# A second mixture of experts, routed instead of dense, in a kernel of six stages

## Chip, cores and metric

The kernel runs on one core of a Trainium2 chip. Its time is the device time in microseconds of one execution; the median of three executions is given. Rows of the profile come from one profiled execution, which has a time of its own.

## The reference, cut

Tokens are 8 x 256 = 2048, each a row x of 128 numbers. Six blocks are added to x in turn: a mixture of the first kind, a linear attention, the first mixture again, a mixture of the second kind, a rotary attention with softmax, the second mixture again. Each block reads a layer norm of x. The second kind is the one that matters:

```
router_probs = softmax(x @ gate_w + gate_b)                    # 8 experts
values, indices = top_k(router_probs, k=2)
values = values / (sum(values) + 1e-9)
h = gelu(einsum('bsd,edi->bsei', x, ew1) + eb1)                # 128 -> 512, all experts
all_outputs = einsum('bsei,eid->bsed', h, ew2) + eb2           # 512 -> 128
moe_out = einsum('bse,bsed->bsd', weights_E, all_outputs)      # two weights per token not 0
return x + mlp(x, sh_w1, sh_b1, sh_w2, sh_b2) + moe_out        # a shared network beside them
```

Its result is halved and added to x. Only two of the eight weights of a token differ from zero. The first kind also picks two of eight experts, has a capacity of 512 slots per expert, and a hidden width of 256.

## The kernel before

The stages are functions called one after the other by `macaron`, with a barrier of all engines between two: `routed_block` (tag m1), `hla_block`, `routed_block` (m2), `mixture_block` with kind "B" (m3), `attention_block`, `mixture_block` (m4). x stays in SBUF as 16 tiles of 128 tokens; NC = 4 is the number of chunks of 512 tokens. Each engine runs its own list in order and waits on semaphores.

`routed_block`, the first kind, is unchanged. It writes the scaled rows to DRAM (`kept_rows`), computes ranks on TensorE with a triangle of ones, builds on DVE and TensorE a table that says for each slot which row belongs in it (`from_row`, `to_row`), and then for eight experts of 512 slots: GpSimd gathers the rows with indirect DMAs of 128 rows (lines 284), TensorE turns them (572), multiplies by the up weights (584) and the down weights (598), ACT and DVE do what lies between, and GpSimd scatters the results to `slot_rows` (292). At the end SP loads `slot_rows` back as Y (274), ACT scales each tile by the token's share (365) and DVE adds it to x (509). All eight experts are gathered ahead of the first scatter. SP loads an expert's weights into one of three buffers `raw` when the down of the expert three before is done (252).

`mixture_block` with kind "B" doesn't route. It runs nine networks (the shared one and eight experts) over all 2048 tokens, in passes over four chunks of 512, with four hidden blocks of 128. To keep fp32 precision each product is three fp32r matmuls: the high parts, and the two cross terms of high and low. Lines 901 to 903 are the up products, 913 to 915 the down products. GpSimd splits the weights (801 to 806) and accumulates results (854); ACT computes the gelu twice (1042, 1043), once kept and once rounded; DVE takes the difference (757) and multiplies by the token's weight, spread over partitions (1201). The middle passes are hardware loops, so an instruction there stands once in the code and runs several times.

`layer_norm` stands at the start of each stage. Its line 128 writes the scaled rows `xr`, which TensorE turns (140).

## Time and profile before

| | us |
|---|---|
| median of three runs | 1384.88 |
| the runs | 1385.62, 1379.04, 1384.88 |
| the profiled execution | 1378.83 |
| its span | 1377.0 |

| stage, from the first step of its norm to the next stage's | us |
|---|---|
| first kind, m2 (483.15 to 617.62) | 134.5 |
| second kind, m3 (617.62 to 870.84) | 253.2 |
| second kind, m4 (1122.21 to the end, 1377.0) | 254.8 |

The page gives busy time per engine. Matmuls overlap, so a sum of their durations is more than the time they take; the starts of a row of them, one after the other, give the pace. The clock share is that of TensorE's full rate: 1.0 is 2.4 GHz, 0.5 is 1.2 GHz. DMA issues are not busy time.

### The profile page before, as it was taken

Reading aid. Unit: us, or ns where it says so; the run is one execution under the profiler, and the core shown is the slowest. Engines: PE = TensorE matmul, PEld = TensorE weight load, DVE = VectorE, ACT = ScalarE, POOL = GpSimd, SP = SyncE. Lnnn points to the kernel's source line nnn. Section 1 sums busy time; section 2 is a strip of 40 time slices with the busy share of each in tenths; the row PEclk is TensorE's granted clock in tenths of the full one; section 3 lists DMA queues with packets and bytes.
Section 4 is the critical chain, followed back from the end, with each engine's and each line's share of the span. In section 5 each row is a group of like instructions: output and inputs, shape, how many; then the busy total and the mean of one; then the engine's idle time right before and its main releaser. Section 6 shows DMA issues by size and latency. Waiting matters only on the chain. (4 is left out here: it accounts for less than half of the span.)

```text
span 1377.0 us, 20243 instructions
## 1 busy us (share of the span) xinstructions
PE 1165.1 (85%) x7090; PEld 858.3 (62%) x7090; DVE 869.8 (63%) x1490; ACT 714.5 (52%) x1251; POOL 390.2 (28%) x368
## 2 busy tenths in 40 slices
PE   5862699999999968607999999569899859999998
PEld 4532477777778845405767777346566537767776
DVE  5423785775748573237789777634655556789786
ACT  2223643434434223236888888213343338888886
POOL 2674200000000017732167444200000030385545
PEclk9886799999999969857999999758999978999999
DMA  5232100000000012220000010100000000000101
GB/s 174 61 96 94 62 1 1 0 0 0 0 0 0 0 66 82 85 90 25 17 24 23 15 31 1 61 0 1 1 2 1 2 31 1 31 17 16 31 16 31
DMA packets 19810, 40.96 MB, mean 30 GB/s; under 512 B 4514, under 2 KB 9414, under 8 KB 19616
## 3 DMA queue, kind: packets, MB, share of 16 engines
q1 hardware_dynamic: 15648, 31.94, 7.0%
q0 software_dynamic: 4096, 8.16, 2.0%
q8 instruction: 38, 0.62, 0.2%
q14 instruction: 28, 0.23, 0.1%
HBM read 30.89 MB, written 9.44 MB: 29 GB/s over the span
## 5 line engine op out<-in xcount | busy, mean ns | idle before, releaser
L757 DVE TENSOR_TENSOR m_hlo<-m_hid,m_hhi 128x512 fp32r<-128x512 f32 x288 | 304.9, 1093 | 88.1 <-ACT m_hhi L1043 86.4
L1042 ACT ACTIVATE m_hid<-PS,m_raw 128x512 f32<-128x512 f32 x288 | 202.9, 705 | 45.6 <-PE PS L903 44.3
L1043 ACT ACTIVATE m_hhi<-PS,m_raw 128x512 fp32r<-128x512 f32 x288 | 204.1, 709 | 0.0
L64 POOL MEMSET m_eps_ln<- 128x1 f32 x4 | 0.4, 98 | 584.8 <-POOLq L1280 325.0
L913 PE MATMUL PS<-m_hhi,m_dnhi 128*128 128x512 f32 x288 | 118.5, 411 | 3.3 <-DVE m_hlo L757 2.8
L140 PE MATMUL PS<-ident,xr 128*128 128x128 f32 x96 | 29.0, 454 | 107.8 <-DVE xr L128 107.8
L901 PE MATMUL PS<-xhi,m_uphi 128*128 128x512 f32 x288 | 118.2, 411 | 1.2 <-ACT m_hhi L1043 0.9
L854 POOL TENSOR_TENSOR m_acc<-m_acc,m_part 128x512 f32<-128x512 f32 x56 | 77.4, 1382 | 131.8 <-DVE m_part L1201 130.9
L903 PE MATMUL PS<-xhi,m_uplo 128*128 128x512 f32 x288 | 114.3, 397 | 0.0
L902 PE MATMUL PS<-xlo,m_uphi 128*128 128x512 f32 x288 | 114.3, 397 | 0.0
L915 PE MATMUL PS<-m_hlo,m_dnhi 128*128 128x512 f32 x288 | 113.9, 395 | 0.0
L914 PE MATMUL PS<-m_hhi,m_dnlo 128*128 128x512 f32 x288 | 113.6, 395 | 0.0
L1365 ACT ACTIVATE h_Ahi<-h_Am 128x512 fp32r<-128x512 f32 x64 | 40.4, 631 | 119.8 <-DVE h_Am L1403 119.8
L1665 ACT ACTIVATE a_PT<-PS 128x768 f32<-128x768 f32 x64 | 51.9, 812 | 97.2 <-PE PS L1892 97.0
L1403 DVE TENSOR_TENSOR h_Am<-PS,tri 128x384 f32<-128x384 f32 x128 | 65.2, 551 | 49.2 <-PE PS L1494 49.2
L1718 DVE TENSOR_REDUCE a_nmax<-PS 128x6 f32<-128x768 f32 x64 | 61.3, 958 | 55.3 <-PE PS L1863 55.3
L140 PEld LDWEIGHTS PS<-ident,xr 128*128 128x128 f32 x96 | 18.0, 195 | 117.5 <-DVE xr L128 101.5
L284 POOL DMA_INDIRECT m_xg<-kept_rows,m_from_row x64 | 64.3, 1005 | 75.0 <-DVE m_from_row L467 56.1
L584 PE MATMUL PS<-m_xe,m_raw 128*128 128x512 f32 x128 | 63.2, 640 | 25.9 <-ACT m_xe L342 25.9
L1403 DVE TENSOR_TENSOR h_Wm<-PS,tri 128x384 f32<-128x384 f32 x128 | 68.9, 554 | 17.4 <-PE PS L1507 17.4
L491 DVE TENSOR_TENSOR m_hid<-m_gate,PS 128x512 f32<-128x512 f32 x32 | 21.7, 687 | 87.6 <-ACT m_gate L350 40.7
L913 PEld LDWEIGHTS PS<-m_hhi,m_dnhi 128*128 128x128 f32 x288 | 54.7, 190 | 27.5 <-DVE m_hlo L757 9.3
(318 smaller groups left out, 2746.0 us busy)
## 6 DMA issues: line engine op xcount, KB each, us to landing
m_raw<-in_mixB SPq DMA_DIRECT2D x18, 516.0 KB, 3.4
m_raw<-in_mixA SPq DMA_DIRECT2D x18, 388.0 KB, 3.4
m_Y<-slot_rows SPq DMA_DIRECT2D x8, 512.0 KB, 5.0
kept_rows<-xr SPq DMA_DIRECT2D x8, 256.0 KB, 2.4
slot_rows<-m_zero SPq DMA_DIRECT2D x4, 512.0 KB, 4.2
x<-in_x SPq DMA_DIRECT2D x4, 256.0 KB, 3.8
m_xg<-kept_rows,m_from_row POOLq DMA_INDIRECT x64, 2.7
slot_rows<-m_ys,m_to_row POOLq DMA_INDIRECT x64, 2.3
```

The lines of the kernel that those rows point to most:

```text
L284: pool.indirect_dma_start(xg[e % GB][:, j, :], None, kept_rows, bass.IndirectOffsetOnAxis(ap=from_row[:, col:col + 1], axis=0), bounds_che ...
L757: engine.tensor_tensor(hlo[k % 2][:, m, :], hid[k % 2][:, m, :], hhi[k % 2][:, m, :].bitcast(F32), ALU.subtract).then_inc(s_lo, 1)
L854: pool.tensor_tensor(acc[:, cols], acc[:, cols], part[k % 2][:], ALU.add).then_inc(s_acc, 1)
L901: pe.matmul(bank, uphi[i][:, w], g["xhi"][:, group(k)], start=True, stop=False)
L902: pe.matmul(bank, uphi[i][:, w], g["xlo"][:, group(k)], start=False, stop=False)
L903: pe.matmul(bank, uplo[i][:, w], g["xhi"][:, group(k)], start=False, stop=True).then_inc(s_ring, 1)
L913: pe.matmul(bank, dnhi[i][:, w], hhi[k % 2][:, f, :], start=f == 0, stop=False)
L914: pe.matmul(bank, dnlo[i][:, w], hhi[k % 2][:, f, :], start=False, stop=False)
L915: ins = pe.matmul(bank, dnhi[i][:, w], hlo[k % 2][:, f, :], start=False, stop=f == nf - 1)
L1042: act.activation(hid[k % 2][:, m, :], src, ACT.Gelu_apprx_tanh, bias=bias)
L1043: act.activation(hhi[k % 2][:, m, :], src, ACT.Gelu_apprx_tanh, bias=bias).then_inc(s_gelu, 1)
L1403: dve.tensor_tensor(dst[u % len(dst)][:, h, :], PS[:, bank + h, 0:BLK], g["tri"][:], ALU.mult).then_inc(done, 1)
```

## The change

`mixture_block` goes, and `shared_block` takes its place in both stages of the second kind. The shared network stays dense over all tokens, in plain fp32. The experts are routed: the 4096 choices are sorted by expert into tiles of 256 slots. An expert's slots begin at a tile's start, so at most 4096/256 + 7 = 23 tiles are needed, and the program always runs 23. Which expert a tile belongs to is known on the chip only: DVE computes a list `eid`, and SP reads tile j's number from it into a register and loads that expert's weights. All 46 gathers stand ahead of all 46 scatters on GpSimd, each tile with buffers of its own. The sorting table has 46 columns, not 32. The matmuls are plain fp32. The bias of the down product comes from one matmul with the tokens' weights. A few constants are loaded behind the weights of the first stage (`load_late`).

```diff
+SLOTS = 256
+TILES = 2 * TOK // SLOTS + NE - 1
+COLS = TILES * SLOTS // P
...
+            if clear:
+                g["load_late"](sp)
...
-def mixture_block(nc, g, tag, kind, weights, out=None):
+def shared_block(nc, g, tag, weights, kept_rows, slot_rows, out=None):
...
         @block.sync
+            sp.wait_ge(s_eid, 1)
+            for j in range(TILES):
+                if j >= RB:
+                    sp.wait_ge(s_down, j - RB + 1)
+                n = sp.value_load(eid[0:1, j:j + 1], min_val=1, max_val=NE)
+                sp.dma_start(raw[j % RB][:], weights[bass.ds(n, 1)].rearrange("a p c -> (a p) c")).then_inc(s_raw[j % RB], 16)
+            sp.wait_ge(s_sc, 16 * 2 * TILES)
+            sp.wait_ge(s_sdown, NC)
...
         @block.gpsimd
+            for j in range(TILES):
+                pool.memset(xg[j][:], 0.0).then_inc(s_blank, 1)
+            pool.wait_ge(s_rows, 16 * NC)
+            pool.wait_ge(s_blank, TILES)
+            pool.wait_ge(s_idx, 4)
+            for j in range(TILES):
+                gather(j)
+            for j in range(TILES):
+                scatter(j)
...
         @block.vector
+            def route_slots():
+                then(dve.tensor_tensor(over[:], count.unsqueeze(2).to_broadcast([P, NE, NE]), steps, ALU.is_gt))
+                then(dve.tensor_reduce(many[:], over[:], AX.X, ALU.add))
+                then(dve.tensor_tensor(tilesum[:], prior, many[:].unsqueeze(1).to_broadcast([P, 2 * NE, NE]), ALU.mult))
+                then(dve.tensor_reduce(upto[:], tilesum[:], AX.X, ALU.add))
...
+            def route_experts():
+                then(dve.tensor_tensor(past[0:1], ends, number, ALU.is_le))
+                then(dve.tensor_reduce(whose[0:1], past[0:1], AX.X, ALU.add))
+                dve.tensor_scalar(eid[0:1], whose[0:1], NE - 1.0, 1.0, ALU.min, ALU.add).then_inc(s_eid, 1)
...
         @block.tensor
+            def up(j):
+                pe.wait_ge(s_xe, j + 1)
+                pe.wait_ge(s_raw[j % RB], 16 * (j // RB + 1))
+                for h in range(2):
+                    pe.wait_ge(s_gelu, SG - 3 + 2 * j + h)
+                    for i in range(2):
+                        f = 2 * h + i
+                        ins = pe.matmul(PS[:, bank(j, h), i * SLOTS:(i + 1) * SLOTS], raw[j % RB][:, f * P:(f + 1) * P],
+                                        xe[j % 2][:], start=True, stop=True)
+                    ins.then_inc(s_ring, 1)
...
+            shared_down(0)
+            shared_down(1)
+            turn_rows(0)
+            turn_rows(1)
+            up(0)
+            for j in range(TILES):
+                if j + 1 < TILES:
+                    up(j + 1)
+                if j + 2 < TILES:
+                    turn_rows(j + 2)
+                down(j)
+                if j < 2:
+                    shared_down(2 + j)
```

TensorE in the stage m3, in a pass over a chunk, before: the up product of one hidden block, the token weights spread to rows (923), then the down product.

```order
L901 MATMUL PS<-xhi,m3_uphi0 128x512
L902 MATMUL PS<-xlo,m3_uphi0 128x512
L903 MATMUL PS<-xhi,m3_uplo0 128x512
L923 MATMUL PS<-wT,m3_pick0 128x512 x2
L913 MATMUL PS<-m3_hhi1,m3_dnhi0 128x512
L914 MATMUL PS<-m3_hhi1,m3_dnlo0 128x512
L915 MATMUL PS<-m3_hlo1,m3_dnhi0 128x512
```

TensorE in the same stage now, in the tile loop: per tile four up matmuls (1076), two transposes (1066) of a later tile, and eight down matmuls (1090) of the tile before.

```order
L1076 MATMUL PS<-m3_xe0,m3_raw1 128x256 x4
L1066 MATMUL PS<-ident,m3_xg5 128x128 x2
L1090 MATMUL PS<-m3_raw0,m3_hid1 128x128 x8
L1076 MATMUL PS<-m3_xe1,m3_raw2 128x256 x4
L1066 MATMUL PS<-ident,m3_xg6 128x128 x2
L1090 MATMUL PS<-m3_raw1,m3_hid0 128x128 x8
```

So the up of tile j + 1 stands between the gelu and the down of tile j, and each up reads the `raw` buffer that the down of three tiles before has left.

SP in the stage m3 before: weights without a condition, then a loop with the network's number in a register.

```order
L763 DMA m3_raw0<-in_mixB 128x1032
L763 DMA m3_raw1<-in_mixB 128x1032
L767 UNCONDITIONAL_BRANCH
L767 ISA
L763 ISA
L763 DMA m3_raw0<-in_mixB 128x1032
```

SP in that stage now: the rows to DRAM, and then 23 times a register's load from `eid`, two bound checks, the address and the transfer.

```order
L761 DMA m3_shared<-in_mixB 128x1032
L765 DMA kept_rows<-xr 128x512 x4
L771 TENSOR_LOAD m3_eid
L771 ISA x2
L772 ISA
L772 DMA m3_raw0<-in_mixB 128x1032
L771 TENSOR_LOAD m3_eid
```

The TENSOR_LOAD is new, and from tile 3 on it is the instruction that waits for the down of three tiles before.

GpSimd in that stage now: after the norm's constants there is no arithmetic, only memsets and indirect DMAs.

```order
L804 MEMSET m_wfull 128x256
L805 CAST tilelanesb<-tilelanes 128x46
L807 MEMSET m_xg 128x256 x23
L791 DMA m_xg<-kept_rows,m_from_row 128x128 x46
L799 DMA slot_rows<-m_ys,m_to_row 4096x128 x46
```

Before, the same stage of GpSimd was splits of weights and accumulations, with no DMA.

## Rows read from the trace of the kernel before

**Rows 1.** The page, part 1: busy time, share, instructions.

```profile
PE 1165.1 (85%) x7090; PEld 858.3 (62%) x7090; DVE 869.8 (63%) x1490; ACT 714.5 (52%) x1251; POOL 390.2 (28%) x368
```

**Rows 2.** Stretches: length, busy per engine, clock share, DMA share, GB/s.

```profile
483.10:617.60 134.50, 78.00 (x369) 51.41 (x369) 54.05 (x147) 40.09 (x85) 67.50 (x75) 0.75 0.25 81
617.60:870.80 253.20, 236.23 (x984) 177.23 (x984) 202.14 (x255) 201.32 (x343) 119.94 (x98) 0.96 0.06 19
1122.20:1377.00 254.80, 236.72 (x984) 177.28 (x984) 199.82 (x239) 201.38 (x343) 119.08 (x97) 0.96 0.07 23
```

**Rows 3.** Groups of 617.6 to 870.8: busy us, mean ns, idle before.

```profile
L913 PE MATMUL PS<-m_hhi,m_dnhi 128*128 128x512 f32 x144 | 59.3, 412 | 1.5 <-DVE m_hlo L757 1.4
...
L914 PE MATMUL PS<-m_hhi,m_dnlo 128*128 128x512 f32 x144 | 56.7, 394 | 0.0
```

**Rows 4.** Timeline of GpSimd, stage m2: start us, duration us, instruction.

```profile
517.11 1.07 POOL L284 DMA_INDIRECT m_xg<-kept_rows,m_from_row  x1 [30.12 <-DVE m_from_row L467]
...
557.62 1.00 POOL L284 DMA_INDIRECT m_xg<-kept_rows,m_from_row  x1 [0.31 <-issue]
...
598.93 0.98 POOL L292 DMA_INDIRECT slot_rows<-m_ys,m_to_row  x1 [0.30 <-issue]
```

**Rows 5.** Timeline of DVE, stage m2 and the start of m3.

```profile
483.15 0.19 DVE L101 TENSOR_TENSOR m_mean<-st 128x16 f32<-128x16 f32 x1 [0.30 <-PEq L1280]
...
487.10 1.12 DVE L128 TENSOR_SCALAR xr<-x,m_mean,m_scl 128x128 f32<-128x128 f32 x4
...
507.24 1.23 DVE L447 TENSOR_TENSOR m_E<-lanesb,m_highb 128x1024 bf16<-128x1024 bf16 x1
...
516.03 0.18 DVE L467 TENSOR_SCALAR m_from_row<-m_to_row 128x32 int32<-128x32 int32 x1
...
617.62 0.19 DVE L101 TENSOR_TENSOR m_mean<-st 128x16 f32<-128x16 f32 x1 [1.63 <-PEq L2077]
...
619.67 9.57 DVE L128 TENSOR_SCALAR xr<-x,m_mean,m_rstd 128x128 f32<-128x128 f32 x12
```

**Rows 6.** Timeline of TensorE in the expert loop of m2; last, a group of ACT's.

```profile
543.22 0.60 PE L572 MATMUL PS<-ident,m_xg 128*128 128x128 f32 x4
543.65 1.95 PE L598 MATMUL PS<-m_raw,m_hid 128*128 128x128 f32 x16
545.44 3.60 PE L584 MATMUL PS<-m_xe,m_raw 128*128 128x512 f32 x8
...
549.31 1.95 PE L598 MATMUL PS<-m_raw,m_hid 128*128 128x128 f32 x16
...
567.38 5.12 PE L584 MATMUL PS<-m_xe,m_raw 128*128 128x512 f32 x8 [10.46 <-ACT m_xe L342]
...
L350 ACT ACTIVATE m_gate<-PS 128x512 f32<-128x512 f32 x16 | 9.4, 597 | 11.2 <-PE PS L584 11.2
```

**Rows 7.** SP: a weight load's issue; loads of both kinds; a scatter.

```profile
551.29 0.33 SPq L252 DMA_DIRECT2D m_raw<-in_mixA  x1
...
DMA to landing us min/median/max: 3.0/3.4/3.8
...
L763 SPq FUSED_REGOPS  x12: 43/46/51, 666.1 to 1299.0; - x12
...
DMA to landing us min/median/max: 3.2/3.4/4.9
...
slot_rows<-m_ys,m_to_row POOLq DMA_INDIRECT x64, 2.3
```

The first landing line is that of the first kind's weights, 388 KB, between 530 and 590; the second is that of the second kind's, 516 KB, all 18 of them.

**Rows 8.** Timeline of DVE: last addition of m2, last step of the kernel.

```profile
614.39 0.69 DVE L509 TENSOR_TENSOR x<-x,m_Z 128x512 f32<-128x512 f32 x1
...
1373.64 0.69 DVE L1208 SCALAR_TENSOR_TENSOR x<-PS,x 128x512 f32<-128x512 f32 x1 [1.27 <-PE PS L953]
```

**Rows 9.** Stretches: a wait in m2, and the stage of attention.

```profile
546.00:556.00 10.00, 10.00 (x50) 6.31 (x49) 2.46 (x6) 2.12 (x4) 7.86 (x8) 1.00 0.45 134
556.00:567.00 11.00, 0.92 (x9) 0.73 (x7) 0.65 (x2) 1.83 (x4) 8.26 (x10) 0.68 0.27 84
940.00:1120.00 180.00, 160.99 (x1565) 105.90 (x1566) 94.26 (x180) 69.44 (x104) 0.00 (x0) 0.99 0.01 1
```

More of the change, by code:

```diff
@@ L708, in mixture_block @@
-        kept = sb("kept", [P, TOK])
-        half = sb("half", [P, 1])
-        s_raw = [sem(f"s_raw{i}") for i in range(2)]
+        wk, wkh = sb("wk", [P, 2, NT]), sb("wkh", [P, 2, NT])
+        pick = sb("pick", [P, 2, NT, NE])
+        sel = sb("sel", [P, NT, NE], BF16)
+        over, many = sb("over", [P, NE, NE]), sb("many", [P, NE])
+        tilesum, upto = sb("tilesum", [P, 2 * NE, NE]), sb("upto", [P, 2 * NE])
+        past, whose = sb("past", [P, TILES, NE]), sb("whose", [P, TILES])
+        eid = sb("eid", [P, TILES], I32)
@@ new lines, in shared_block @@
+        adj = sb("adj", [P, NT, NE])
+        at = sb("at", [P, 2, NT, NE])
+        slot = sb("slot", [P, 2 * NT])
+        whole, low = sb("whole", [P, 2 * NT], I32), sb("low", [P, 2 * NT], I32)
+        lowb, highb = sb("lowb", [P, 2 * NT], BF16), sb("highb", [P, 2 * NT], BF16)
+        L = sb("L", [P, 2 * NT, P], BF16)
+        E = sb("E", [P, 2 * NT, COLS], BF16)
+        H = sb("H", [P, 2 * NT, 2, COLS], BF16)
+        gone = sb("gone", [P, COLS])
+        to_row = sb("to_row", [P, COLS], I32)
@@ L1051, in one_pass, with shared_gelu @@
[L1051 to L1057 removed]
+            def shared_gelu(k):
+                act.wait_ge(s_shared, 16)
+                for m in range(F):
+                    act.wait_ge(s_ring, F * k + m + 1)
+                    act.activation(shid[:, k, m, :], PS[:, 4 + m, :], ACT.Gelu_apprx_tanh,
+                                   bias=shared[:, WC - 6 + m:WC - 5 + m]).then_inc(s_gelu, 1)
@@ L1087, in _ @@
+            rows_in(0)
+            rows_in(1)
+            gelu(0)
+            for j in range(TILES):
+                if j + 1 < TILES:
+                    gelu(j + 1)
+                if j + 2 < TILES:
+                    rows_in(j + 2)
+                rows_out(j)
+            for k in range(NC):
+                weigh_rows(k)
         @block.vector
@@ L1261, in _ @@
-            weigh(LAST, 0, NC - 1)
-            for k in range(1, NC):
-                final(k)
+            dve_norm(dve)
+            route_logits()
+            route_softmax()
+            route_top(0)
+            route_top(1)
+            route_shares()
+            route_slots()
+            route_table()
+            route_experts()
+            route_index()
+            route_weights()
+            for k in range(NC):
+                skip(k)
+            for k in range(NC):
+                add_shared(k)
@@ L2019, in macaron @@
             g[name + "b"] = sb(name + "b", [P, width], BF16)
-        for name, shape in small.items():
+        g["tilelanesb"] = sb("tilelanesb", [P, COLS], BF16)
+        for name, shape in list(small.items()) + list(late.items()):
             g[name] = sb(name, shape)
@@ L2066, in routed @@
             routed_block(nc, g, tag, a["mixA"], kept_rows, slot_rows)
-        order = [lambda: routed("m1"), hla, lambda: routed("m2"), lambda: mixture("B", "m3"),
-                 attention, lambda: mixture("B", "m4", out.rearrange(tokens, p=P))]
+        order = [lambda: routed("m1"), hla, lambda: routed("m2"), lambda: shared("m3"),
+                 attention, lambda: shared("m4", out.rearrange(tokens, p=P))]
         if isinstance(stages, int):
```

741 lines of the change are left out of this document (283 added, 458 removed).

## The prediction, made before the changed kernel was run

> **What bounds the kernel now.** I read the page's head first, then a table of stretches. The program is six stages one after the other, with a barrier between two, so a change inside a stage moves the end one for one. TensorE leads the page [rows 1]. The two stages of the second mixture kind run from 617.6 to 870.8 and from 1122.2 to 1377.0 [rows 2]. In both TensorE is busy for 93% at a mean granted share of 0.96, DVE and ACT for 80%. The groups of the first of them [rows 3] show why: six lines of matmuls, 144 instructions of each, two of them shown, take 394 to 412 ns each and overlap; 864 of them in a stage at the 0.23 us from one start to the next (236 us busy by 984 records, less the long ones of the start) are some 200 us. That is three fp32r products for each of the dense products: 9 networks x 4 chunks x 8. TensorE waits there for almost nothing (1.5 us on line 913). So both stages are bound by dense work on TensorE, which the change removes. What bounds a routed stage is to be read from the stage of the first kind at 483 to 617, which has the same build: it is 134.5 us long, TensorE is busy for 78 us only [rows 2], and GpSimd issues an indirect DMA every 1.3 us without a pause from 517.11 to 598.93 [rows 4].
>
> **What goes.** 864 matmuls of 512 columns per stage, the weight splits and accumulations on GpSimd, the hi/lo halves on ACT and DVE. Nothing of it stays beside, so I don't take a difference: I build the new stage from rows and set it against 253.2 us (617.6 to 870.8) and 254.8 us (1122.2 to 1377.0).
>
> **First part: from the stage's start to the first gather.** In the stage of the first kind this is 483.15 to 517.11 = 34.0 us [rows 4, 5]. The second kind's normalisation is shorter: its first scaled row starts 2.05 us after the start (617.62, 619.67) against 3.95 us (483.15, 487.10) [rows 5], -1.9; memsets on GpSimd, now 23 of half the size, ran beside the small steps where 3.95 was measured, so I give 0.5 back. After that TensorE's transposes and router matmuls pace both alike. Slots: three more small DVE steps net, at 0.3 = +0.9. Table: two of the passes over 32 x 32 columns (1.23 us each, and one at 0.4) become 32 x 46, times 0.44 = +1.2; the L passes stay. The three expert-number steps (+0.9) stand where a gated product (0.7) stood, +0.2. Sum **34.9 us**. The shares (0.7) lie in the gap in which DVE waits for the ranks, where another product of that length lay.
>
> **Second part, GpSimd.** 46 gathers and 46 scatters stand in a row; 64 of them took (598.93 - 517.11)/63 = 1.299 us from one start to the next, the gathers alone (557.62 - 517.11)/31 = 1.307 [rows 4]. 91 steps are **118.2 us** from the first gather to the start of the last scatter, and it can't be less. The pace is the same in all 64 rows, whatever share of their slots is filled, so I take it for tiles that are part empty too.
>
> **Second part, TensorE.** An fp32 matmul has two records, a transpose one. A warm expert is 5.66 us (543.65 to 549.31) [rows 6]: 4 transposes 0.43, 8 matmuls of 128 columns 1.79 (to 545.44), 4 of 512 columns the remaining 3.44. So a transpose is 0.108 us, a record of 128 columns 0.112, of 512 columns 0.43. A tile of 256 slots is 4 matmuls of 256 columns, 8 x 0.215 = 1.72, two transposes 0.22, and 8 matmuls of 128 columns, 16 x 0.112 = 1.79: **3.73 us**, and 23 of them 85.8. The shared network's down is 20 matmuls, 4.48 us, four times. Counted from the first gather: the table's matmuls end at -2.0; two chunks of the shared up (16 records, the first five at the low clock after DVE's long table, 0.86 each) end at 7.0; the 16 turned weights at 9.2; two shared downs at 18.2; turning two tiles and ACT's copy, 19.2; up, up, down at 24.6; a shared down 29.1; tile and shared down 37.4; down of tile 2 at 41.1. Without a stall 18 further tiles at 3.73 and the last pieces of 5.3 end at **113.5**. The last scatter starts 2.7 later (0.1 wake, 0.4 copy, 0.9 as from the end of DVE's list at 516.21 to GpSimd's start at 517.11 [rows 4, 5], one scatter 1.3): 116.2, just ahead of GpSimd's own 118.2. ACT has per tile six passes of half the 512 columns that take 597 ns [rows 6], under 3.6 us, so it is not in the way.
>
> **The stall.** The weights of tile j go into the buffer of tile j-3, so SP waits for down(j-3), reads the expert number from SBUF into a register, computes the address and issues; up(j) comes 3.73 us of TensorE work after that down. Let L be the time from the end of down(j-3) to up(j) free to start. Where L is over 3.73, every second tile waits by the difference: tiles 5, 7, ... 21, nine of them. The pieces of L: SP issues 0.03 us after TensorE's end (549.31 + 1.95 = 551.26, and 551.29) [rows 6, 7]; four register steps, two for the address and two bound checks, at 46 ns, 0.2 in all; landing of 516 KB 3.2/3.4/4.9 us, taken with no gathers beside it [rows 7], 388 KB under gathers 3.0/3.4/3.8 [rows 7], so I take 3.65; TensorE's wake 0.1. The register's read from SBUF is in no row. Below it lies a register step, 0.05; a transfer's whole round trip, 2.3 (a scatter's landing [rows 7]), is the end above. It crosses to a memory and back, but with no descriptor and no completion write: I take 1.0. L = 0.03 + 1.0 + 0.2 + 3.65 + 0.1 = 5.0, the stall 1.25, nine of them **11.3 us**. Down of the last tile then ends at 124.8 and the last scatter starts at **127.5 us**: the load of weights, not GpSimd, sets the end. The bounds: with 0.05 and 3.4 L is 3.8, GpSimd decides (118.2); with 2.3 and 4.9 it is 7.5, the stalls 34 us, the last scatter at 150.2.
>
> The Trainium skill, "DMA: Bandwidth & Descriptors", section "Latency and other measured facts", gives a register load a floor of some 600 ns. No row here shows one. By that floor, as an estimate, L would be 4.6 and the time 7 us below the forecast.
>
> **Third part.** From the last scatter's start to the next stage's first step is 598.93 to 617.62 = 18.7 us [rows 4, 5]: landing, four loads of Y, 32 copies on ACT, the additions. In the last stage no next stage starts, and the store of the last chunk ends it: last addition over at 614.39 + 0.69, 16.1 after 598.93, plus 2.7 as now (from 1373.64 + 0.69 to 1377.0) = 18.8 [rows 8].
>
> **Outside the two stages.** Four small loads leave the start of the program, and eight stand behind the last weight load of the first stage, ahead of SP's wait for that stage's scatters. That wait covers them, since the scatters are paced by GpSimd and end long after the last down. If the cover were gone they would cost what eight issues cost, a few us. I put this part at nothing, either way.
>
> **The sum.** First mixture stage: 34.9 + 127.5 + 18.7 = 181.1 against 253.2, gain 72.1. Second: 34.9 + 127.5 + 18.8 = 181.2 against 254.8, gain 73.6. The profiled execution took 1378.83 us (span 1377.0), so 1378.8 - 145.7 = 1233. The median shown is 1384.88, 6 above that execution, and the runs spread over 6.6; I forecast **1235 us**.
>
> **The rivals.**
> *GpSimd alone sets the end.* For it: without a stall the two are 2 us apart, and the register's read may be short. Against: it needs L under 4.2. Stages 171.8 and 171.9, gain 164.3: 1214 to 1218.
> *Long loads.* For it: up to 4.9 us of landing is in the rows, and gathers, weights and scatters now share the queues. Stages 203.8 and 203.9, gain 100.3: 1278. Half of that cost gives 1256.
> *TensorE falls to its low level at each wait for weights.* After the 10.5 us wait at 556 to 567 the granted share was 0.68 and the next eight records took 5.12 us, not 3.44 [rows 6, 9]. If each of the nine waits cost those 1.7 us, it is 15 per stage: 1265. Against it: the waits here are near 1.2 us, and the stage at 940 to 1120, busy for 89% with many short waits, was granted 0.99 [rows 9]. The Trainium skill, "TensorE: Matmul & The Clock Gate", section "HAM oscillation — how this bites in real kernels", says that a kernel whose small tiles wait for a DMA can start every tile cold; by that rule the time is this rival's, and the row of 940 to 1120 speaks against it.
> *Slower than before.* TensorE at 1.2 GHz through the whole tile loop, since its waits never end. Its work from the table on is 6.9 + 1.7 + 17.9 + 85.8 = 112.3 us warm, 224.6 cold; the last scatter starts at 226, the stages are 280 each, and the kernel takes 1430. It decides from a last scatter at 199.6 (253.2 - 34.9 - 18.7), that is with three quarters of the work cold. Against it stand 1.00 at 546 to 556 [rows 9] and the same order of work.
> *Gathers first don't overlap as planned*: the masked slots or 46 transfers in flight slow GpSimd to 1.5 us each, 138 us, stages of 191: 1254.
>
> **Chances.** Forecast (1222 to 1248) 0.50; GpSimd alone (1206 to 1222) 0.20; long loads (1248 to 1290) 0.15; clock at each wait 0.06; slow GpSimd 0.05; cold throughout 0.04. The range leaves out the last and the far halves of the others: 1208 to 1270. All but the cold case are faster by far more than 0.5%, about what a measurement of this kernel can tell from no change: faster 0.95, same 0.01, slower 0.04.
>
> **What would show it.** In the profile after: GpSimd's first gather 34 to 36 us after the stage's start, and 92 indirect DMAs there 1.3 us apart; DMA waits ahead of up in every second tile, of about 1.2 us, and GpSimd waiting for the last tiles; both stages near 181 us; a granted share of 0.95 or more in the loop. It is wrong if no such waits stand there, if GpSimd runs through without a pause (then 118 decides), or if the loop's tile is not 3.73 us.

## The result, and the profile after

The changed kernel took **1256.54 us** (median of 4 runs, 1253.89 to 1263.49) against 1385.25 us (4 runs) for the kernel before: a ratio of **0.9087, 95% interval 0.9042 to 0.9132**. Forecast were 1235 us in a range of 1208 to 1270, so the time lies inside, 21.5 us above the forecast. Of the 146 us that the sum expected, the profiled execution shows 122.5 (span 1377.0 to 1254.5). Executions more than 1.5% above the fastest of their kernel are left out of every ratio here.

The page of the changed kernel, part 1, as [rows 1] for the kernel before:

```profile
PE 997.9 (80%) x6928; PEld 755.2 (60%) x6928; DVE 554.3 (44%) x1194; ACT 476.6 (38%) x965; POOL 346.5 (28%) x412
```

TensorE lost 167 us of busy time and DVE 315; the time fell by 122. In the two second-mixture stages, where TensorE was busy for 93%, it is busy for 78 to 79% now: it waits out the start and the tail. The stretches of the changed kernel, with the columns of [rows 2]. The first three lines are one second-mixture stage, cut at its first gather and at the start of its last scatter; then the attention stage; then the other second-mixture stage:

```profile
619.10:658.40 39.30, 25.68 (x116) 17.47 (x117) 30.04 (x76) 12.40 (x18) 6.32 (x27) 0.63 0.12 41
658.40:789.55 131.15, 121.85 (x788) 105.22 (x787) 5.29 (x8) 60.55 (x150) 90.56 (x92) 0.99 0.41 126
789.55:806.72 17.17, 0.00 (x0) 0.00 (x0) 8.73 (x24) 9.49 (x33) 1.02 (x3) 0.50 0.34 122
806.72:1064.63 257.91, 215.13 (x1776) 141.84 (x1776) 125.90 (x242) 84.84 (x129) 4.09 (x9) 0.83 0.03 9
1064.63:1254.50 189.87, 147.68 (x903) 122.82 (x903) 40.86 (x91) 82.40 (x200) 97.83 (x119) 0.87 0.35 112
```

Against the prediction, piece by piece, in us (the second number is that of the last stage, where it differs):

| piece | predicted | measured |
|---|---|---|
| stage start to first gather | 34.9 | 39.3 |
| first gather to start of last scatter | 127.5 | 131.2 / 131.7 |
| last scatter to end of stage | 18.7 / 18.8 | 17.2 / 18.9 |
| the two stages | 181.1 + 181.2 | 187.6 + 189.9 |
| attention stage (before 251.4) | 251.4 | 257.9 |
| all ahead (before 617.6) | 617.6 | 619.1 |

So of the 23.2 us by which the gain is short (145.7 less 122.5), 15.2 stand in the two stages, 6.5 in a stage that the change does not touch, 1.5 ahead of them. Three rows of the trace say where to look.

First, GpSimd and DVE at the start of the stage (timelines: start us, duration us, instruction). Two tiny DVE steps, each a multiplication of 16 columns by a constant, stand until GpSimd's train of 23 memsets ends:

```profile
619.53 5.88 POOL L807 MEMSET m_xg<- 128x256 f32 x23
```

```profile
619.93 5.51 DVE L110 TENSOR_SCALAR m_var<-m_m 128x16 f32<-128x16 f32 x1
620.01 5.44 DVE L111 TENSOR_SCALAR m_mean<-m_mean 128x16 f32<-128x16 f32 x1
625.89 0.25 DVE L113 RECIPROCAL m_rstd<-m_sd 128x16 f32<-128x16 f32 x1 [0.43 <-ACT m_sd L74]
626.18 2.14 DVE L131 TENSOR_SCALAR xr<-x,m_mean,m_rstd 128x128 f32<-128x128 f32 x8
```

Second, TensorE in the first shared down: one 128-token tile takes 1.51 us from start to start (668.63 to 670.14), 1.50 in the mean, where the prediction counted ten records at 0.112:

```profile
668.63 1.16 PE L1053 MATMUL PS<-m_shared,m_shid 128*128 128x128 f32 x8
669.72 0.48 PE L1055 MATMUL PS<-b2B,m_wT 16*128 16x128 f32 x2
670.14 1.16 PE L1053 MATMUL PS<-m_shared,m_shid 128*128 128x128 f32 x8
```

Third, TensorE in the tile loop. A step, from one tile's up matmuls to the next tile's, takes 3.81 to 3.84 us where the weights are there, and more where they are not: of the 18 steps behind tile 4 in this stage eleven take 4.2 us or longer, the longest 4.95. Here the down of tile 2, the up of tile 4, the down of tile 3 and the up of tile 5:

```profile
703.32 1.95 PE L1090 MATMUL PS<-m_raw,m_hid 128*128 128x128 f32 x16
705.10 1.89 PE L1076 MATMUL PS<-m_xe,m_raw 128*128 128x256 f32 x8
706.83 0.38 PE L1066 MATMUL PS<-ident,m_xg 128*128 128x128 f32 x2
707.05 1.95 PE L1090 MATMUL PS<-m_raw,m_hid 128*128 128x128 f32 x16
709.38 1.97 PE L1076 MATMUL PS<-m_xe,m_raw 128*128 128x256 f32 x8 [0.38 <-issue]
```

GpSimd is not the bound: from about 93 us after its first gather it waits for finished tiles (waits of GpSimd, 640 to 800: us in total, times, longest us):

```profile
POOL slot_rows L799 <- ACT m_ys L844: 16.5, 12, 2.6
```

### The profile page after: what moved, and what is told of

It reads as the page before. It is cut to its first block and busy times, and to the rows that moved or that the text cites. A ratio compares the mean times of both kernels' runs of the same rounds, so it can differ in the third digit from the quotient of the medians.

```text
span 1254.5 us, 19095 instructions
## 1 busy us (share of the span) xinstructions
PE 997.9 (80%) x6928; PEld 755.2 (60%) x6928; DVE 554.3 (44%) x1194; ACT 476.6 (38%) x965; POOL 346.5 (28%) x412
## 5 line engine op out<-in xcount | busy, mean ns | idle before, releaser
L143 PE MATMUL PS<-ident,xr 128*128 128x128 f32 x96 | 26.9, 452 | 119.8 <-DVE xr L131 119.8
L791 POOL DMA_INDIRECT m_xg<-kept_rows,m_from_row x92 | 92.6, 1007 | 93.4 <-DVE m_from_row L971 66.0
L799 POOL DMA_INDIRECT slot_rows<-m_ys,m_to_row x92 | 90.4, 983 | 54.3 <-ACT m_ys L844 33.6
L838 ACT ACTIVATE m_hid<-PS,m_raw 128x256 f32<-128x256 f32 x184 | 75.7, 470 | 65.6 <-PE PS L1076 65.4
L1076 PE MATMUL PS<-m_xe,m_raw 128*128 128x256 f32 x368 | 89.3, 386 | 11.2 <-issue 10.6
L999 DVE TENSOR_TENSOR x<-x,m_shid 128x512 f32<-128x512 f32 x16 | 11.0, 689 | 193.2 <-ACT m_shid L853 192.8
L143 PEld LDWEIGHTS PS<-ident,xr 128*128 128x128 f32 x96 | 18.9, 209 | 125.7 <-DVE xr L131 109.9
L1090 PE MATMUL PS<-m_raw,m_hid 128*128 128x128 f32 x736 | 89.4, 275 | 0.0
L1090 PEld LDWEIGHTS PS<-m_raw,m_hid 128*128 128x128 f32 x736 | 85.8, 192 | 0.1
L589 PE MATMUL PS<-m_xe,m_raw 128*128 128x512 f32 x128 | 68.8, 688 | 21.2 <-ACT m_xe L347 21.2
L289 POOL DMA_INDIRECT m_xg<-kept_rows,m_from_row x64 | 64.4, 1007 | 75.4 <-DVE m_from_row L472 56.6
L1076 PEld LDWEIGHTS PS<-m_xe,m_raw 128*128 128x128 f32 x368 | 66.3, 190 | 23.4 <-issue 14.4
L297 POOL DMA_INDIRECT slot_rows<-m_ys,m_to_row x64 | 63.1, 987 | 19.5 <-issue 18.9
L589 PEld LDWEIGHTS PS<-m_xe,m_raw 128*128 128x128 f32 x128 | 27.0, 222 | 52.1 <-issue 28.3
L1399 PE MATMUL PS<-h_Wm,h_V 128*64 128x256 f32 (+1 forms) x512 | 55.1, 339 | 0.0
```

Of the source, the lines that this page charges most:

```text
L289: pool.indirect_dma_start(xg[e % GB][:, j, :], None, kept_rows, bass.IndirectOffsetOnAxis(ap=from_row[:, col:col + 1], axis=0), bounds_che ...
L297: pool.indirect_dma_start(slot_rows, bass.IndirectOffsetOnAxis(ap=to_row[:, col:col + 1], axis=0), ys[e % 2][:, j * P:(j + 1) * P], None, ...
L589: pe.matmul(PS[:, 4 + m, :], raw[e % RB][:, f * P:(f + 1) * P], xe[e % 2][:], start=True, stop=True).then_inc(s_ring, 1)
L791: pool.indirect_dma_start(xg[j][:, i, :], None, kept_rows, bass.IndirectOffsetOnAxis(ap=from_row[:, col:col + 1], axis=0), bounds_check=TO ...
L799: pool.indirect_dma_start(slot_rows, bass.IndirectOffsetOnAxis(ap=to_row[:, col:col + 1], axis=0), ys[j][:, i * P:(i + 1) * P], None, boun ...
L838: ins = act.activation(hid[j % 2][:, f, :], PS[:, bank(j, h), i * SLOTS:(i + 1) * SLOTS], ACT.Gelu_apprx_tanh, bias=raw[j % RB][:, WC - 6 ...
```

## The experiments

Each kernel is the changed one with one edit, if nothing else is said. Whole times vary by 1% and more from run to run on these chips (the kernel before: 1379 to 1406 us), more than most edits bring, so the verdicts are taken from the stages of the profiled executions; the ratio stands beside them. "Front" is start to first gather, "middle" first gather to start of the last scatter, "loop" the 19 tiles from the up matmul of tile 4 to the end of the last down. Pairs are the two second-mixture stages.

| kernel | ratio to before, 95% | front | middle | loop | attention |
|---|---|---|---|---|---|
| changed | 0.9087 (0.9042 to 0.9132) | 39.3, 39.3 | 131.2, 131.7 | 81.2, 80.9 | 257.9 |
| changed, again (e12) | 0.9087 (0.9010 to 0.9163) | 39.3, 39.3 | 131.1, 132.9 | 80.3, 83.0 | 257.7 |
| memsets late (e1) | 0.8914 (0.8845 to 0.8983) | 34.3, 34.2 | 130.5, 132.5 | 81.3, 81.7 | 258.4 |
| fixed experts (e2) | 0.9051 (0.8993 to 0.9108) | 39.3, 39.3 | 125.9, 126.4 | 75.6, 76.4 | 258.4 |
| number first (e3) | 0.9006 (0.8927 to 0.9085) | 39.3, 39.3 | 127.5, 128.6 | 77.0, 78.6 | 257.5 |
| four buffers (e4) | 0.8916 (0.8846 to 0.8987) | 39.3, 39.3 | 123.5, 123.1 | 72.7, 72.7 | 261.1 |
| bias of 128 rows (e5) | 0.8985 (0.8918 to 0.9051) | 39.3, 39.3 | 127.5, 126.7 | 83.6, 82.2 | 269.0 |
| by turns (e6) | 0.9174 (0.9100 to 0.9249) | 39.3, 39.3 | 136.8, 135.6 | 81.7, 81.9 | 263.0 |
| busy tail (e7) | 0.9090 (0.9040 to 0.9141) | 39.3, 39.3 | 133.2, 131.6 | 82.8, 81.0 | 256.6 |
| three edits (e10) | 0.8819 (0.8770 to 0.8868) | 34.2, 34.2 | 118.3, 118.4 | 72.7, 72.7 | 253.0 |
| five edits (e11) | 0.8771 (0.8707 to 0.8834) | 34.2, 34.2 | 118.5, 118.6 | 72.7, 72.7 | 256.5 |

The kernel unchanged, run again, shows what two executions of one program differ by: 0 in the front, up to 1.3 us in the middle, up to 2.1 in the loop, 0.2 in the attention stage (which the other kernels spread over 253 to 269).

> The changed kernel itself once more, as the measure for the two kernels beside it on the same chip. Expected: 0.909 of the kernel before, about 1255; the two second-mixture stages 187.6 and 189.9 within 2 us each, the attention stage between 257 and 262, since in the earlier runs its time followed the sum of (1 - granted clock) over the stage.

**Memsets after the scaled rows.**

```diff
+            pool.wait_ge(s_xr, NT)
             for j in range(TILES):
                 pool.memset(xg[j][:], 0.0).then_inc(s_blank, 1)
```

> GpSimd starts its 23 memsets only when all scaled rows of the second mixture kind are written; nothing else is changed. In the changed kernel the two VectorE multiply-add instructions of the ranking prologue (L110, L111) stood for 5.51 and 5.44 us until the train of 23 memsets had ended, and the first gather left 39.3 us after the stage's start, where the prediction had 34.9. Theory (the memsets hold VectorE up, and that set the first gather back): the two instructions fall to under 0.3 us, start to first gather falls from 39.3 to 34.9 us, 4.4 us in each of two stages, and the whole goes from 1256.5 to about 1247 us (ratio 0.993 to the changed kernel). Rival 1 (the two waited for something else, such as their input): they stand as long as before and the time is the same within 0.2%. Rival 2 (the memsets only move their price: 23 of them now stand ahead of the first gather on GpSimd, 0.25 us each = 5.9 us, and begin when the last scaled row is written): the gather is as late or up to 2 us later than in the changed kernel.

Measured: the same two DVE steps, in the timeline of this kernel:

```profile
618.30 0.17 DVE L110 TENSOR_SCALAR m_var<-m_m 128x16 f32<-128x16 f32 x1
618.39 0.17 DVE L111 TENSOR_SCALAR m_mean<-m_mean 128x16 f32<-128x16 f32 x1
619.24 0.25 DVE L113 RECIPROCAL m_rstd<-m_sd 128x16 f32<-128x16 f32 x1 [0.68 <-ACT m_sd L74]
```

From 5.51 to 0.17 us, and the front from 39.3 to 34.3 us in both stages, 5.0 each, a little more than expected. The theory holds: memsets on GpSimd hold up a DVE multiplication of 16 columns (the expectation calls it a multiply-add) that needs nothing of theirs. Which resource the two share, the runs don't show.

**Where the stall of the tile loop comes from.** Three kernels. With the number fixed, so that some tiles get another expert's weights:

```diff
-                n = sp.value_load(eid[0:1, j:j + 1], min_val=1, max_val=NE)
-                sp.dma_start(raw[j % RB][:], weights[bass.ds(n, 1)].rearrange("a p c -> (a p) c")).then_inc(s_raw[j % RB], 16)
+                sp.dma_start(raw[j % RB][:], weights[1 + j * NE // TILES]).then_inc(s_raw[j % RB], 16)
```

> The weights of a tile are loaded from an expert number fixed in the program (about the right one for tiles that are evenly spread, not for all), so no register is read from memory ahead of a load; some tiles get another expert's weights, so the output is not the reference's, while all sizes, gathers, scatters and matmuls stay. In the changed kernel the time from a tile's last down matmul to the up matmul that may use the refilled buffer was about 4.1 us against 3.73 us of work to cover it, and the 18 steps of the loop that start after the prologue took 4.21 us each. Theory (reading the number, 0.27 us, and the 0.15 + 0.06 + 0.03 us of register steps lie in that chain): the chain falls to about 3.4 us, under 3.73, the steps come down to 3.75 to 3.9 us, and the loop of each stage falls by 6 to 8 us, the whole from 1256.5 to 1241 to 1245. Rival (the stall is the landing of the 128 KB, 3.3 to 4.5 us from issue, or a cost of every step that no load sets): the steps stay at 4.1 to 4.2 us and the whole is within 0.2%.

With the number read ahead of the wait (the value_load line moved above the wait for s_down, nothing else):

> SyncE reads the expert number of the next tile before it waits for the buffer to come free, not after; everything is computed as before. Theory (the register read stands in the chain from buffer free to weights there): the same gain as with fixed numbers, 6 to 8 us in each stage's loop, whole about 1241 to 1246, steps 3.75 to 3.9 us; from the last down's end to the DMA's issue 0.75 us falls to about 0.3. Rival (landing alone or a cost of each step): no change beyond 0.2%. If this gains clearly less than the kernel with fixed numbers, the steps that build the address after the wait (0.15 us and less) or the form of the load with an address from a register have a price of their own.

With one more buffer:

```diff
-    RB = 3
+    RB = 4
```

> Four buffers for the weights of a tile in place of three; nothing else. A refill may then begin one whole tile (3.73 us) earlier, so that 4.1 us have 7.5 us to hide in. Theory (the stall is the refill chain of the third buffer): the steps of the tile loop fall from 4.21 to 3.73 us, the loop of each stage by 8.9 us; if GpSimd's gathers and scatters (91 x 1.30 = 118.2 us as a floor from first gather to last scatter's start) do not take over, first gather to last scatter start goes from 131.2 and 131.7 to about 122.5, and the whole to about 1239. Rival 1 (each tile has a cost that no load sets, such as a wait on ScalarE or VectorE, or the gathered rows): steps stay above 4.0 and the whole within 0.3%. Rival 2 (GpSimd takes over): first gather to last scatter start stays above 125.

Measured, in the groups of TensorE between 700 and 785 us, first the changed kernel, then fixed experts, number first, four buffers (busy us, mean ns, idle just before and what ended it):

```profile
L1076 PE MATMUL PS<-m_xe,m_raw 128*128 128x256 f32 x160 | 39.0, 386 | 5.4 <-issue 5.4
```

```profile
L1075 PE MATMUL PS<-m_xe,m_raw 128*128 128x256 f32 x160 | 38.3, 382 | 2.0 <-issue 1.9
```

```profile
L1076 PE MATMUL PS<-m_xe,m_raw 128*128 128x256 f32 x160 | 38.6, 384 | 2.6 <-issue 2.6
```

```profile
L1076 PE MATMUL PS<-m_xe,m_raw 128*128 128x256 f32 x160 | 37.9, 380 | 0.0
```

The label "issue" names no releaser, but four buffers take the idle time away to 0.0 and bring every one of the last 18 steps to 3.73 or 3.74 us, as the prediction's count of a tile. The whole stall is thus the refill of the third buffer: 8.5 and 8.2 us in a stage. Fixed numbers give back 5.5 and 4.5 of it, reading the number early 4.2 and 2.3; both less than the 6 to 8 expected. The chain did get shorter as meant: from the end of the down that frees a buffer to the DMA's issue (median over tiles 5 to 22) 0.75 us pass in the changed kernel, 0.18 with the number read first, 0.03 with fixed numbers. But a landing (of 516 KB, not the 128 KB of the expectation) is not always 3.4 us: with fixed numbers the steps are 3.73 to 3.81 but for four and five of 3.9 to 5.2. So of 8.3 us roughly 5 hang on the register's read and address and roughly 3 on the spread of landings, which only a further buffer covers. The split is rough, as the loop of one and the same program differs by up to 2.1 us.

**The bias of the shared down with 128 rows.**

```diff
-        wT = sb("wT", [16, TOK])
+        wT = sb("wT", [P, TOK])
...
-                    ins = pe.matmul(res, wT[:, (4 * k + t) * P:(4 * k + t + 1) * P], g["b2B"][0:16, :],
+                    ins = pe.matmul(res, wT[:, (4 * k + t) * P:(4 * k + t + 1) * P], g["b2B"][:],
```

The rows behind the 16th are zeros: `b2B` is filled up in DRAM, `wT` by one more memset on GpSimd.

> The bias of the shared down comes from a matmul pair whose operands have 128 rows (16 real ones, the rest zeros) in place of 16; everything else as in the changed kernel, and one memset of 1 MB more for the zeros. In the changed kernel this pair stood for 0.41 us in each 128-token tile of the shared down, beside 1.09 us for the 8 records of the down itself, 1.50 together where the prediction had 1.12. Theory (the 16-row operand is what costs): the pair falls from 0.41 to about 0.2, each shared down of 4 tiles from 6.0 to 5.2 us, four of them give 3 us in each stage, first gather to last scatter's start 131.2 to about 128. Rival (it is the change from one accumulation to another, or simply one more fp32 pair of 128 columns, whatever its rows): the pair stays at about 0.4 us and the stage the same within 0.7 us.

Measured, in TensorE's timeline of this kernel:

```profile
666.75 1.06 PE L1055 MATMUL PS<-m_shared,m_shid 128*128 128x128 f32 x8
667.64 0.39 PE L1057 MATMUL PS<-b2B,m_wT 128*128 128x128 f32 x2
667.87 1.06 PE L1055 MATMUL PS<-m_shared,m_shid 128*128 128x128 f32 x8
```

A 128-token tile takes 1.12 us now, not 1.50; the eight records beside the pair became faster too (0.89 for 1.09), so the gain was twice the expected one: the two steps of the loop that hold a shared down fell from 11.47 and 9.74 to 10.03 and 8.20, which is 1.5 us for each shared down, 6.1 in a stage by four. The middle gained 3.6 and 5.0 of it, since the loop behind took 2.4 and 1.3 us more, about what the loop of one program differs by. The cost of the form with 16 rows is shown; what TensorE does between two forms of tile is not.

**Scatters and gathers by turns.**

```diff
-            for j in range(TILES):
+            for j in range(8):
                 gather(j)
             for j in range(TILES):
                 scatter(j)
+                if j + 8 < TILES:
+                    gather(j + 8)
```

> GpSimd issues the gathers of 8 tiles first, and then by turns the scatter of tile j and the gather of tile j+8, in place of all 46 gathers ahead of all scatters; the work is the same. In the changed kernel GpSimd has 33.6 us of room by the end (it waits for ScalarE's results from about 92 us after the first gather). Theory (TensorE and the chain of weight loads set the end, the gathers run far ahead): the stages are the same within 1 us each, first gather to last scatter's start 131.2 and 131.7. Rival 1 (the order matters, because a scatter that waits for its results holds up the next gather): gathers of tile j+8 come 8 tiles ahead, so only if the wait of one scatter exceeds some 20 us does TensorE starve; then the loop's steps rise above 4.5 us. Rival 2 (46 gathers in a row crowd the weight loads early in the loop): the steps of the first ten tiles fall below 4.2 us.

Measured: 5.7 and 3.9 us slower in the middle, against the theory, and by neither rival's way. TensorE's loop is as long as before (81.7 and 81.9), its last down ends where it did, but the last scatter starts 7.9 and 7.7 us after it and not 3.3. GpSimd's timeline shows why:

```profile
678.54 1.00 POOL L791 DMA_INDIRECT m_xg<-kept_rows,m_from_row  x1 [0.30 <-issue]
687.64 1.02 POOL L799 DMA_INDIRECT slot_rows<-m_ys,m_to_row  x1 [8.10 <-ACT m_ys L846]
688.96 1.00 POOL L799 DMA_INDIRECT slot_rows<-m_ys,m_to_row  x1 [0.30 <-issue]
690.27 1.04 POOL L791 DMA_INDIRECT m_xg<-kept_rows,m_from_row  x1 [0.30 <-issue]
691.62 1.00 POOL L791 DMA_INDIRECT m_xg<-kept_rows,m_from_row  x1 [0.31 <-issue]
697.38 1.02 POOL L799 DMA_INDIRECT slot_rows<-m_ys,m_to_row  x1 [4.75 <-ACT m_ys L846]
```

The first scatters wait (19.1 us in all, 8.1 and 4.8 the first two) at a time when GpSimd still has gathers that it could issue. Its 118.2 us of work and these waits are together about the 136.8 measured; with the kinds by turns its pace is also a little slower, 1.31 to 1.35 us, some 2 us in the stage. In the changed kernel all gathers stand ahead of the first scatter, and fill exactly that time. The order costs nothing in TensorE's terms and decides GpSimd's.

**TensorE kept busy through the tail.**

```diff
+            pe.wait_ge(s_gelu, SG + 2 * TILES)
+            for q in range(24):
+                pe.matmul(PS[:, 4 + q % 4, :], shared[:, 0:P], g["xT"][:, 0:W512], start=True, stop=True)
```

> After the last down matmul of each second mixture kind TensorE runs 24 matmuls of 512 columns whose results nobody reads, about 18 us of work, while the last scatters and the adding up of the tail go on. In the kernel before TensorE worked until 5 us before the attention stage, in the changed kernel it stands idle for the 20.4 us before that stage, and the stage took 257.9 us at a granted clock of 0.50 to 0.57 for its first 75 us, against 251.4 us with 0.83 at first and 0.50 to 0.69 after. Theory (the attention stage takes over the clock that TensorE's idle time leaves behind, and that is what it lost): with the idle time filled the stage starts at a clock of 1.00 and takes 251 to 253 us; the tail itself stays at 17.2 and 18.9. Rival 1 (the stage's own sparse start lowers the clock whatever comes ahead): the clock is 0.5 to 0.6 from 10 us on and the stage stays within 1.5 us of 257.9. Rival 2 (a power limit, work ahead costs clock later): the stage gets longer than 259.

Measured: 256.6 us, 1.3 less; that is not the theory's 251 to 253, and lies within the 1.5 us of rival 1. Stretches of the attention stage, 0 to 20 and 90 to 100 us from its start, in the kernel before, the changed one, and this one (of each line the last number but two is the granted share):

```profile
870.84:890.84 20.00, 11.33 (x41) 8.56 (x42) 11.92 (x37) 6.13 (x11) 4.30 (x7) 0.67 0.29 105
...
960.84:970.84 10.00, 8.83 (x87) 5.93 (x85) 6.25 (x10) 3.72 (x6) 0.00 (x0) 1.00 0.01 2
```

```profile
806.72:826.72 20.00, 10.66 (x34) 7.73 (x35) 13.12 (x37) 5.16 (x10) 4.05 (x7) 0.50 0.30 105
...
896.72:906.72 10.00, 10.00 (x52) 6.92 (x55) 3.54 (x8) 1.90 (x3) 0.00 (x0) 0.57 0.00 0
```

```profile
807.75:827.75 20.00, 10.26 (x37) 7.39 (x38) 13.11 (x37) 5.78 (x11) 4.05 (x7) 0.79 0.32 105
...
897.75:907.75 10.00, 9.38 (x59) 6.24 (x60) 4.74 (x8) 2.04 (x4) 0.00 (x0) 0.66 0.00 0
```

The first 20 us do get a higher share, 0.79 for 0.50. But the changed kernel run again has 0.67 there, with TensorE as idle ahead of it as before, and reaches the end of the row maxima (46 to 49 us into the stage) 1.5 us sooner than the first time; this kernel is 1.8 sooner. So what the idle time costs can't be told from the spread of one program. The larger part of the loss comes at 90 to 100 us: a fall to 0.57 that the kernel before doesn't have. It isn't bound to the change either. The changed kernel run again and the one with three edits show 1.00 there:

```profile
898.29:908.29 10.00, 8.93 (x82) 6.05 (x78) 6.49 (x13) 4.19 (x7) 0.00 (x0) 1.00 0.00 0
```

```profile
879.00:889.00 10.00, 8.93 (x80) 6.05 (x80) 6.60 (x13) 4.07 (x7) 0.00 (x0) 1.00 0.01 2
```

The first of them loses as much later (0.93 over the 130 us that follow); the second loses nothing there and takes 253.0 us. Over all profiles the stage's time follows its mean granted share: 251.4 and 253.0 us at 0.87, 256.5 to 257.4 at 0.86, 257.7 at 0.85, 257.9 to 258.4 at 0.83 and 0.84, 261.1 to 264.2 at 0.80 to 0.82, and 269.0 at 0.79, in the kernel with the bias of 128 rows, which leaves this stage alone.

**Sixteen of 23 tiles.**

```diff
+        RUN = 16
...
-            for j in range(TILES):
+            for j in range(RUN):
```

> The loops of the second mixture kind run over 16 of the 23 tiles; gathers, products and scatters of tiles 16 to 22 are left out, so part of the choices never gets its expert and the output is not the reference's. The shared part and the tail stay. Theory (TensorE with its weight loads sets the end, 4.2 us a tile): each stage loses 7 x 4.2 = 29.5 us, the whole falls by 59 to about 1197. Rival (GpSimd's 1.30 us for each gather and scatter sets it, 4 instructions a tile less the overlap): 7 x 4 x 1.30 = 36.4 us a stage, or 7 x 2.6 = 18.2 if only the scatters are in the way.

Measured: the middle falls from 131.2 to 101.7 and from 131.7 to 100.8, by 29.4 and 30.9 us for 7 tiles, 4.2 to 4.4 each; one run, 1202.54 us. That is the loop's step and neither of GpSimd's two figures, so TensorE with its loads sets the end over the whole length of the loop.

**Three edits together** (memsets late, four buffers, bias with 128 rows):

> Three edits of the changed kernel at once, each seen alone before: the 23 memsets wait for the scaled rows (start to first gather 39.3 to 34.3 us), four weight buffers (first gather to last scatter's start 131.4 to 123.3), the bias operands with 128 rows (6.1 us less ahead of the tile loop). TensorE's own chain would then take 123.3 - 6.1 = 117.2 us from the first gather to the last scatter's start; GpSimd's 92 instructions at 1.299 us each, of which 91 stand ahead of the last, take 118.2. Theory (the two are now equal, and GpSimd's is the floor): 118.2 to 120 us, the stages 34.3 + 119 + 17.2 = 170.5 and 172.2 us, 34.8 us less than in the changed kernel together, whole about 1220 to 1224, ratio 0.885 to the kernel before. Rival 1 (GpSimd has no part in it): 117.2, 2 to 4 us less in all. Rival 2 (scatters that wait for late results add to the GpSimd time): 122 or more. The attention stage stays between 257 and 269.

Measured: 118.34 and 118.35 us in the middle, 0.1 above GpSimd's 118.2, with TensorE's last down done 5.5 us before the last scatter starts. GpSimd's waits from 640 to 800 us in this kernel:

```profile
POOL slot_rows L799 <- issue: 12.8, 42, 0.3
POOL slot_rows L799 <- ACT m_ys L846: 1.2, 4, 0.3
```

The 16.5 us of waiting are gone, and no pause is over 0.3 us. The stages are 170.1 and 171.2, 36.2 us less together than in the changed kernel, the whole 1224.19 us (median of 6 runs). Against the 0.9087 of the changed kernel run beside it, the ratio is 0.8819, and the intervals (0.8770 to 0.8868, 0.9010 to 0.9163) are well apart: this version beats both kernels.

**Five edits** (22 matmuls in the tail, and the attention stage's memsets behind its scaled rows, besides):

> The three edits and two more: 22 matmuls of 512 columns on TensorE after the last down (results not read), so that the attention stage does not follow 20 us of idle TensorE, and the attention stage's memsets of 128x1024 wait for its scaled rows. Expected against the kernel with three edits: the two multiply-add instructions at the attention stage's start fall from 2.2 to under 0.3 us (1.3 us), the stage's first stretches start at 0.8 in place of 0.5 of the clock (1.6 us by 50 us into the stage), together 3 us in the attention stage; the tails the same within 0.5 us. Rival (clock spent early is taken back by more drops later in the stage): milestones up to 50 us into the stage come 3 us earlier, its end does not.

Measured: the two DVE steps fell from 2.20 to 0.17 us, and the stage's first scaled row came 1.7 us earlier (2.1 us after its start, 3.8 in the changed kernel). By the row maxima 1.2 us were left of it. The share was not kept this time (0.66 in the first 10 us against 0.62 with three edits), and later drops made the stage 256.5 us, 3.5 more than with three edits. The whole, 1220.58 us at 0.8771 (0.8707 to 0.8834), can't be told from that with three.

## Why the prediction came out as it did

**What was right.** What each stretch is bound by. TensorE's count without a stall: 113.5 us to the end of the last down were forecast; with four buffers it ends at 120.2 and 119.8, and less the 6.1 us of the bias form that is 113.7 to 114.1; with the three edits it ends at 112.8 and 112.9. A tile of 3.73 us: 3.73 to 3.74. GpSimd's 118.2: measured 118.3, once it alone decides. That the refill chain comes between the two and sets the end, as "The stall" said. The tail: 18.7 and 18.8 against 17.2 and 18.9. The moved small loads at nothing: the stages ahead ended at 617.5 to 620.8 us in the profiles of the changed kernel and its variants, at 617.6 before, so no cost over the spread, though one of a us or two is not ruled out.

**The first part** was 4.4 us short, in each stage. The step that failed gave 0.5 back for the memsets, on the word that they "ran beside the small steps where 3.95 was measured". That word was right, and the row was at hand: beside the eight memsets of that stage the first of the two DVE steps took 1.13 us, where it takes 0.17 alone. In the kernel before, stage m2, DVE and GpSimd:

```profile
483.98 1.13 DVE L107 TENSOR_SCALAR m_var<-m_m 128x16 f32<-128x16 f32 x1
```

```profile
483.17 3.82 POOL L298 MEMSET m_xg<- 128x512 f32 x8
```

Beside the 23 it took 5.51, and with them behind the scaled rows the part is 5.0 us shorter: 34.3, where the prediction without its 0.5 has 34.4. The rest of the part was thus right to 0.1 us.

**The second part, the shared down**: a term that was mis-sized. Its 20 matmuls, 40 records at 0.112, gave 4.48 us; measured are 6.0. The step took the price of a 128-row record for one with 16 rows. The run with 128 rows brings 1.12 for each of four tiles, 4.48, the forecast to the digit. Cost: 6.1 us in each stage.

**The stall** was 11.3 us for a chain L of 5.0; measured were 8.2 to 8.5 in the loop. The chain of tile 5 took 4.1 (the down of tile 2 ends at 705.27, the up matmul of tile 5, which uses its buffer, starts at 709.38), the shortest of this stage; the median over tiles 5 to 22 is 4.2 to 4.3. The pieces, in a list of SP's instructions on the load's line (duration ns, min/median/max; first and last start, us), first all 23 of the stage, then tile 5's alone:

```profile
L771 SPq TENSOR_LOAD <-m_eid x23: 262/268/472, 656.5 to 776.6; - x23
L771 SPq FUSED_REGOPS  x23: 152/152/181, 657.1 to 776.9; - x23
L771 SPq SEQ_ASSERT  x23: 18/18/28, 657.3 to 777.1; - x23
```

```profile
L771 SPq TENSOR_LOAD <-m_eid x1: 264/264/264, 705.3 to 705.3; - x1
L771 SPq FUSED_REGOPS  x1: 152/152/152, 705.6 to 705.6; - x1
```

The read that I put at 1.0 stands for 0.27 us, and the next step starts 0.3 us after it (0.5 at the first read of the stage). The Trainium skill, "DMA: Bandwidth & Descriptors", section "Latency and other measured facts", has about 600 ns for it; the trace is below that, and the measured 0.3 us holds here. The checks and the address took 0.4 us where I had 0.2, so the issue comes 0.75 us after the down, not 1.23. The landing was 3.4 in the median, 3.65 forecast.

What covers the chain was mis-sized too. Where nothing waits, an up matmul starts 0.17 us before the recorded end of the down ahead of it (705.10 and 705.27), so a chain counted from a down's end is covered by 3.56 us and not by 3.73. By the prediction's own pattern a chain of 4.25 then costs nine times 0.69, 6.2 us. That is an estimate from these rows; the 2 us left to the measured 8.2 to 8.5 come from landings over the median (up to 4.5 us in the loop) and from the step behind a stall, which takes 3.81 us and not 3.73. So L was too long by 0.75, 6.8 us over nine tiles, and the cover, the spread of landings and the slower steps were left out, some 4 us. That the two cancelled to within 3 us is luck.

Term by term the middle of the first stage was short by 3.7 us: 6.1 from the bias form, 0.6 from the last scatter, which starts 3.3 us after the last down and not 2.7, less 2.8 of stall and 0.2 of the rest.

**Outside at nothing** failed by 6.5 us in the attention stage. Its steps, set against the same steps before: the first scaled row is 1.7 us late, since the two DVE steps stood 2.20 us beside the stage's own memsets and 0.45 before; the row maxima's end is 2.8 us late, 49.0 us after the start; the first addition to x is 6.6 late, at 104.1, and it stays at that. The first is shown (five edits take it away). For the second there is a cause to argue, the share of 0.50 in the first 20 us behind 24.6 us of idle TensorE (786.3 to 810.9), where it was 5.6 us before the change (868.5 to 874.0); the runs don't separate it from the spread. The third, the fall at 90 to 100 us, is there in some executions of one and the same program and not in others: over all these runs the stage took 253 to 269 us. What sets the granted share stays open. The kernel before was profiled in one of its quick runs, 6.4 us under its median; a sum made against that one had to be lifted by 6, not by 2.

**The rivals.** Long loads asked for 204 us a stage: refuted, the landings were 3.3 to 5.3 us over the 23 tiles, with a median of 3.4. TensorE at its low level at each wait: refuted, since the loop ran at a granted share of 1.00 (705.1 to 786.3) with a wait of up to 1.1 us ahead of most tiles. The Trainium skill's section "HAM oscillation — how this bites in real kernels" in "TensorE: Matmul & The Clock Gate" tells of tiles whose DMA wait is longer than their own work; here a wait of at most 1.1 us stands beside 3.73 us of work, so its case is not met, and the prediction read too much into it when it gave this rival that rule. Cold throughout: refuted by the same 1.00. GpSimd slowed to 1.5 us each: 1.30. GpSimd alone: not in the changed kernel, and true to 0.2 us once the refill and the bias form are out of its way. Its condition was worked out wrong: by the prediction's own sum, 118.2 less 116.2 leaves nine stalls of 0.22 us, so L had to be under 3.95, not under 4.2.

## What to carry to other kernels

A chain that refills a buffer has to be shorter than the work that covers it by the spread of the landings and not by their median; where the two are near, one more buffer (8 us a stage here) is worth more than trimming the chain (2 to 5 us). Count the cover from the same point as the chain. Price a matmul by a row of its own form, rows included, and a train of memsets by what DVE does beside it.

## What the runs showed of the hardware that I had not expected

- 23 memsets of 128x256 on GpSimd (5.88 us) held two 16-column DVE multiplications by a constant for 5.51 us, to the end of the train; three of 128x1024 (2.74 us) held the same two for 2.20 in the attention stage, but in the kernel before for 0.45 only, where the train had begun 0.3 us later in the stage. Eight of 128x512 (3.82 us) held them for 1.13. Why such a step sometimes slips in between two memsets and sometimes not, the runs don't show. Additions and products of two tensors of the same size that began beside them took 0.17 to 0.19.
- A pair of fp32 records with a 16-row operand among 128-row ones costs 0.38 us more than a 128-row pair: 0.41 for 0.22 itself, and 0.20 on its neighbours.
- GpSimd's pace of indirect DMAs is nearly the same in gathers (1.30 us) and scatters (1.29), and 1.31 to 1.35 by turns, while all queues together moved 148 GB/s in the loop.
- A register's read from SBUF stood for 0.26 to 0.47 us, and with four register steps behind it the DMA was issued 0.75 us after TensorE's end.
- The granted clock of one program differs from run to run at the same place: 0.57 and 1.00 at 90 to 100 us into the attention stage. What sets it off stays open. The attention stage's time follows it, from 251 us at 0.87 to 269 at 0.79.
